# Issuing an x1 store ahead of half of the next tile's loads, and making two blocks of signs a unit later

### What is the reference?

```
# x: (2, 8192, 4096) float32; weights 4096 x 4096
def layernorm(x): return (x - mean(x)) / sqrt(var(x) + 1e-5)      # last axis
block_mask = mask.reshape(128, 32, 128, 32).sum(axis=(1, 3)) > 0
w1 = attn_weight * repeat(block_mask, 32, 32)
x = x + layernorm(einsum('bsk,nk->bsn', layernorm(x), w1))        # layer one, x1
w2 = sign(ffn_weight)
x = x + layernorm(einsum('bsi,oi->bso', layernorm(x), w2) + bias) # layer two
```

### Which lines change?

In units 12 to 15 each store of x1 is issued between the first two and the last two of the four x loads of the next tile, where it came behind all four. The signs that a unit's ACT program makes are now the last two blocks of its own unit (6 and 7) and then the first six blocks of the next unit; it made all eight of the next unit. In unit 15 that is six blocks, in units 16 to 22 eight, and in unit 23 two. The normalisations of units 12 to 15 stand at steps 2 and 5 of the loop, where they stood at 3 and 6.

```
@blk.scalar
+                signs = [unit_block0(u) + b for b in (6, 7) if 16 <= u < 24]
+                signs += [unit_block0(u + 1) + b for b in range(6) if 15 <= u < 23]
                 for b in range(8):
-                    if 15 <= u < 23:
-                        n = unit_block0(u + 1) + b
-                        wait_ring_slot(a, n)
-                        sign_piece(n, 0)
-                        sign_piece(n, 1)
-                    if 12 <= u < 16 and b in (3, 6):
-                        normalise(2 * (u - 12) + (b == 6))
+                    if b < len(signs):
+                        wait_ring_slot(a, signs[b])
+                        sign_piece(signs[b], 0)
+                        sign_piece(signs[b], 1)
+                    if 12 <= u < 16 and b in (2, 5):
+                        normalise(2 * (u - 12) + (b == 5))
                     if 16 <= u < 24 and b == 6:
                         normalise(u - 8)
...
@blk.gpsimd
                 if 12 <= u < 16:
                     ta = 2 * (u - 12)
-                    for q in range(4):
-                        load_xp(ta + 1, q)
+                    load_xp(ta + 1, 0)
+                    load_xp(ta + 1, 1)
                     store_x1(ta)
+                    load_xp(ta + 1, 2)
+                    load_xp(ta + 1, 3)
                     if u < 15:
                         load_y1(ta + 2)
-                        for q in range(4):
-                            load_xp(ta + 2, q)
+                        load_xp(ta + 2, 0)
+                        load_xp(ta + 2, 1)
                     store_x1(ta + 1)
                     if u < 15:
+                        load_xp(ta + 2, 2)
+                        load_xp(ta + 2, 3)
                         load_y1(ta + 3)
```

### Where does the old version spend its time?

The page is one execution under the profiler, slowest core; times in us unless marked ns, Lnnn a source line. Parts: engine busy times, 40 slices in busy tenths (PEclk is TensorE's granted clock), DMA queues, the critical chain, the costliest instruction groups (busy, mean ns, idle before and its releaser), DMA issues.

```text
span 1935.4 us, 25514 instructions; the slowest of 8 cores (1923.1 to 1935.4 us)
## 1 busy us (share of the span) xinstructions
PE 1843.5 (95%) x9128; PEld 873.1 (45%) x9216; DVE 973.8 (50%) x1452; ACT 484.1 (25%) x449; POOL 220.0 (11%) x417
## 2 busy tenths in 40 slices
PE   2699999999999999999999999999999999999996
PEld 2445444444444444444444444444444444444442
DVE  6777587966554421566432544533452333332465
ACT  4526100000000000034453534433420110110032
POOL 4224100000011110111000000000001001000110
PEclk7799999999999999999999999999999999999998
DMA  9998799989898853977799999999955566662393
GB/s 301 317 306 260 217 317 314 320 270 282 247 308 254 239 181 111 280 236 219 224 283 282 291 264 284 285 299 280 279 196 144 183 211 201 196 201 71 134 299 160
DMA packets 121693, 471.49 MB, mean 244 GB/s; under 512 B 13520, under 2 KB 13520, under 8 KB 106208
## 3 DMA queue, kind: packets, MB, share of 16 engines
q1 hardware_dynamic: 85248, 289.44, 50.1%
q0 software_dynamic: 36320, 180.40, 28.4%
HBM read 354.45 MB, written 115.34 MB: 243 GB/s over the span
## 4 chain that ended last, share of the span: by engine, by line
PE 85%; DMA 6%; ACT 3%; DVE 3%; issue 2%; POOL 1%; DVEq 0%; SPq 0%; ACTq 0%; POOLq 0%
PE pb L464 83%; DMA ST<-w2s 3%; PE pb L451 2%; ACT HT L777 1%; DVE BNX L631 1%; DMA HT<-x 1%; ACT HT L824 1%; DMA x1d<-HT 1%; DMA HT<-y1d 0%; DMA ST<-x 0%; DVE HT L692 0%; ACT RING L793 0%; DVE BNX L695 0%; DMA y1d<-YS 0%; DVE HT L687 0%
## 5 line engine op out<-in xcount | busy, mean ns | idle before, releaser
L464 PE MATMUL pb<-RING,HT 128*128 128x512 bf16 (+1 forms) x8104 | 1768.6, 379 | 7.8 <-ACT HT L777 3.0
L464 PEld LDWEIGHTS pb<-RING,HT 128*128 128x128 bf16 x8192 | 800.8, 98 | 965.3 <-issue 7.3
L647 DVE BATCH_NORM_STATS2 BNST<-YS 128x6 f32<-128x512 bf16 x240 | 151.1, 680 | 181.7 <-ACT YS L787 181.5
L709 DVE TENSOR_TENSOR YS<-pb,BIA 128x512 bf16<-128x512 f32 x112 | 77.1, 691 | 328.0 <-PE pb L464 327.7
L787 ACT ACTIVATE YS<-pb 128x512 bf16<-128x512 f32 x128 | 74.5, 599 | 572.8 <-PE pb L464 571.7
L622 DVE TENSOR_TENSOR RING<-ST,ME 128x1024 bf16<-128x1024 f32 x122 | 146.2, 1222 | 117.4 <-PE pb L464 62.0
L793 ACT ACTIVATE RING<-ST 128x1024 fp8e4<-128x1024 f32 x128 | 132.1, 1068 | 208.0 <-DMA ST<-w2s 207.2
L601 DVE TENSOR_REDUCE MR<-ST 128x1 f32<-128x1024 int32 x123 | 147.4, 1215 | 44.7 <-DMA ST<-mask 42.5
L816 ACT ACTIVATE ST<-HT,NM,RS 128x2048 f32<-128x2048 bf16 x32 | 65.7, 2088 | 382.7 <-DVE NM L594 378.2
L777 ACT ACTIVATE HT<-pb 128x1024 bf16<-128x1024 bf16 x128 | 121.9, 1042 | 80.6 <-PE pb L451 80.6
L451 PE MATMUL pb<-IDN,HT 128*128 128x128 bf16 x960 | 76.7, 249 | 64.9 <-ACT HT L824 53.8
(11 more groups left out here) (41 smaller groups left out, 292.1 us busy)
## 6 DMA issues: line engine op xcount, KB each, us to landing
ST<-w2s SPq DMA_DIRECT2D x128, 512.0 KB, 13.9
ST<-mask SPq DMA_DIRECT2D x123, 512.0 KB, 10.4
ST<-w1s SPq DMA_DIRECT2D x122, 512.0 KB, 13.7
ST<-x POOLq DMA_DIRECT2D x64, 512.0 KB, 12.9
out<-ST POOLq DMA_DIRECT2D x32, 1024.0 KB, 7.8
HT<-x SPq DMA_DIRECT2D x28, 1024.0 KB, 24.9
y1d<-YS POOLq DMA_DIRECT2D x32, 512.0 KB, 7.6
c1d<-RING POOLq DMA_DIRECT2D x32, 512.0 KB, 10.4
```

The costliest lines, as they stand in the source:

```text
L464: ins = t.matmul(bank(b), HT[:, c:c + 128], w[:, e * 512:(e + 1) * 512], start=(first and e == 0), stop=(last and e == 3))
L647: v.bn_stats(BNST[:, c:c + 6], YS[:, i * 512:(i + 1) * 512]).then_inc(sem["bns"], 1)
L709: v.tensor_tensor(YS[:, i * 512:(i + 1) * 512], bank(i), BIA[:, (slab % 2) * 512:(slab % 2) * 512 + 512], op=OP.add).then_inc(sem["ev2"], 1)
```

### How long did it take before?

| what | value |
|---|---|
| time, median of 3 runs (lowest to highest) | 1934.36 us (1932.96 to 1937.94) |
| profiled execution, time | 1937.42 us |
| its span, slowest core (all cores) | 1935.4 us (1923.1 to 1935.4) |
| granted TensorE clock, mean per core | 0.980 to 0.988 |
| PE busy | 1843.5 us (95%) |
| DVE busy | 973.8 us (50%) |
| ACT busy | 484.1 us (25%) |
| DMA, mean over the span | 244 GB/s |
| last chain | PE 85%, DMA 6%, ACT 3%, DVE 3% |
| y1d stores, x loads (512 KB each), issue to landing | 7.6 us, 12.9 us |

### What happened to the run time?

About level: a run takes 0.4% less time than it did.

| what | before | after |
|---|---|---|
| time, median of the runs made together | 1935.74 us | 1927.95 us |
| ratio (95% interval) | | 0.996 (0.9948 to 0.9971) |
| profiled execution, time | 1937.42 us | 1927.81 us |
| its spans over the 8 cores | 1923.1 to 1935.4 us | 1918.3 to 1925.8 us |
| PE busy, slowest core | 1843.5 us | 1841.7 us |

What follows compares the result with a forecast made beforehand. TensorE was taken to bound the kernel; 5 to 6 us after unit 12 plus 4.6, perhaps 1.8 more, after unit 15 made about 10 to 11, taken as 10: 1924.5 us, range 1918 to 1931.

Steps and rivals of the forecast that it cites:

- The step on the first boundary (after unit 12): After unit 12: 512 KB x 2 of loads leave from ahead of each store; gap and clock give back 5 to 6 us.
- The feared wait of VectorE for the two x pieces behind the store: Units 12 to 15: VectorE waits for x pieces now behind the store, giving back some of the 4.3 us; no size given.
- The step on the second boundary (after unit 15): After unit 15: four sign pieces, about 4.2 us, go behind the evictions; transposed evictions end by about 1013.8, 4.6 us gained.
- The gap of 5 us in unit 16 that was feared: Strongest opposite case: layer two's first x1 store meets the sign loads, unit 16 gets a 5 us gap: 1937 us.
- the one that gains least sets the end: Whole kernel: cores differ in their gaps and the least gaining sets the end, so about 10 to 11 us became 10.
- The 1.8 us of clock in unit 16: At the boundary after unit 15: perhaps 1.8 us more gained by the clock, besides the 4.6 us.

### Why was the prediction right in its mechanism and 2 us too large in its gain?

The prediction said 1924.5 us, 10 us less than the 1934.36 us that it counted from. The whole change took 1927.95 us against 1935.74: 7.8 us less, ratio 0.996 (0.9948 to 0.9971).

**The cause of the gain.** TensorE stood still, or ran at a lower clock, at two boundaries between units. The first half of the change (the store issued ahead of two of the loads) closes one, the second half (four sign pieces put behind the evictions, the normalisations a step earlier) shortens the other. With the store order alone the kernel took 1931.51 us against 1936.27 (4.8 us less by the medians, 4.2 by the means), and with the signs and steps alone 1932.45 us (3.8 and 3.7 us less). The sum, 8.6 us by the medians and 7.9 by the means, is that of the whole change (7.8 and 7.6 us) within the intervals of these runs, about 2 us each way for each half. Nothing is given back later: from the end of unit 16's matmuls to the end all kernels take 862.7 us.

**The step on the first boundary (after unit 12) held.** It said that 1 MB less ahead of the x1 store in its queue makes it land at least 4.3 us sooner, and that 4 us of the gap and some clock, 5 to 6 us, come back. The store came into use 10.48 us after its issue, as a mean of the cores, where it had been 15.59 us: 5.1 us sooner (two other kernels with the old order had 14.40 and 15.08 us). The gap closed entirely on all eight cores. The stretch from the end of unit 12's matmuls to the transposes behind unit 13 fell from 63.69 to 58.91 us, 4.8 us, of which 3.3 us were the gap and the rest lower clock. The feared wait of VectorE for the two x pieces behind the store was 0.72 us on the slowest core, and the store was issued 17.0 us ahead of the end of the unit's matmuls there, where it had been 16.3 us: no later.

**The step on the second boundary (after unit 15) held in its arithmetic.** It said that with four sign pieces fewer ahead of the evictions TensorE restarts 8.4 us after the unit's matmuls, bound by the 7.5 us of evictions of the transposed tiles. All eight cores measured 8.44 us, and with the signs and steps alone it is the same 8.44 us. The signs that were put off are never waited for: behind this boundary TensorE's only wait with the signs and steps alone is 2.1 us, for the transposed tiles. The gap of 5 us in unit 16 that was feared did not come either.

**What was off is the size of the terms: the gaps of the profiled core in one execution were taken for those of the kernel.** The profile shows the slowest core, and it is the slowest partly because its gaps were long. It stood 5.59 us after unit 12, and took 13.0 us from the end of unit 15's matmuls to the restart; the means of the eight cores were 3.30 and 10.99 us. That core gained 12.3 us from the end of unit 12's matmuls to its end (1114.3 to 1102.0), more than the 10 to 11 foretold: 7.7 us at the first boundary, 4.6 at the second, and nothing by the clock in unit 16. The execution was a long one too. Its cores' spans average 1930.1 us, but 1928.0 over the 18 executions of the kernel before that were made with the experiments, and 1921.7 over five of the kernel after. So the average core gained 6.3 us, the slowest core of each execution 8.2 us (1933.9 to 1925.7) and the fastest 3.4 us (1921.6 to 1918.2). The prediction took half a microsecond off because "the one that gains least sets the end"; it is the other way round: the slowest core gained more than the others, but less than in the one execution that it was read from. These averages are of two series of runs, with a scatter of about half a microsecond.

**The 1.8 us of clock in unit 16 came on some cores only.** A gap of 2.12 us remains there, and behind it three cores still took 54.35 us to the end of the unit and five took 52.66. As a mean that is 1.1 us less than before, and none on the slowest core.

**What now sets the end** is when a core reaches the end of unit 12. In the profile after, the cores end unit 12's matmuls between 817.6 and 823.8 us and need 1100.3 to 1102.2 us from there, all of them. The change doesn't touch what lies before unit 12. The gap after unit 12 was 0.6 to 5.6 us long on the cores of one execution, and its length follows from how late the normalisation, which waits for the store, began against the end of the matmuls; why that differed so much has not been tried and stays open. So does the share of the normalisation steps in the second gain: with the steps alone the stretch after unit 15 was 10.3 us as a mean, 0.7 us below before.

### What carries over to other kernels?

When a wait ends with a transfer, look at what is queued ahead of it in the same queue, and move behind it what is wanted later: here 1 MB put behind the store made it land 5.1 us sooner, and with another 1 MB put behind it the wait passed on to another engine and the time didn't move. In an engine's program, work whose result is wanted 40 us later doesn't belong ahead of an eviction that another engine waits for. And take the size of a gap from all cores, and where possible from several executions, before pricing it: the profiled core is chosen for being slow, and its gaps here were longer than those that the change found in most executions.

### What did the runs show of the hardware?

**A gap can cost more than its length, by TensorE's clock.** Stretches of core 4 (us, then busy us and number of instructions of each engine, granted clock, DMA share, GB/s). Before, the gap after unit 12, the transposes behind it and the unit after that; then, in the kernel after, the same transposes without a gap, the remaining gap of unit 16 and the 5 us behind it:

```profile
821.00:826.60 5.60, 0.06 (x1) 0.00 (x0) 0.00 (x0) 4.38 (x3) 0.00 (x0) 0.79 0.92 292
826.65:832.50 5.85, 5.84 (x64) 5.78 (x66) 5.48 (x11) 5.85 (x11) 1.54 (x2) 0.62 0.15 54
832.55:887.50 54.95, 54.69 (x250) 24.95 (x255) 31.33 (x61) 16.28 (x15) 6.37 (x12) 1.00 0.77 234
```

```profile
823.79:827.50 3.71, 3.71 (x65) 3.67 (x65) 3.00 (x9) 3.17 (x5) 1.54 (x2) 1.00 0.60 195
...
1006.60:1008.70 2.10, 0.00 (x0) 0.02 (x1) 0.00 (x0) 2.10 (x4) 0.00 (x0) 1.00 0.03 8
1008.71:1013.70 4.99, 4.99 (x16) 1.97 (x17) 0.00 (x0) 2.67 (x3) 0.55 (x1) 0.66 0.39 128
```

The clock falls within the gap of 5.6 us and stays low for part of the transposes, which take 5.84 us instead of 3.74. The remaining gap of 2.1 us is passed at full clock, and the clock is 0.66 as a mean of the 5 us after it on this core, which is 1.7 us lost; on core 1, one of the five where the unit took 52.66 us from the restart, it is 1.00 there. Behind the transposes of units 13 and 14, which no gap follows, the next unit's matmuls take 55.2 us on core 4 as they do at full clock. So a gap as short as 2.1 us was followed by a loss of 1.7 us on some cores and of none on others: on three of eight here, and on six of eight in the kernel with each store ahead of all four loads. What decides it is not shown. A mean between the two levels is time spent at each: the Trainium skill, "TensorE: Matmul & The Clock Gate", Part 1, has 1.2 and 2.4 GHz as the only states of this gate. The trace agrees in so far as the 64 transposes and the 244 matmuls take longer in step with the granted clock: 3.74 us at 1.00 against 5.84 us at 0.62, and 52.66 us against 54.35 us.

**A queue's backlog is paid for with the other queue's traffic too.** While the store was on its way on core 4, its own queue moved 3.75 MB before and 2.46 MB after, and the other queue 1.47 and 0.84 MB. Each megabyte less in its own queue went with about half a megabyte less of the other queue, on this one core. The Trainium skill, "DMA: Bandwidth & Descriptors", section "Queues, rings and completion order", says that each DMA engine takes turns between the queues that have work, packet by packet. The traces agree in so far as both queues moved data in every part of 3 to 5 us of the two windows; the other one had 26 and 27% of the engines' time as a mean, and between 4 and 48% in such a part, so that the turns themselves are not seen.
